# Turning x by DMA transposes in a fused attention and feed-forward layer

### What does this kernel compute?

```python
def _L0_attn_ref(x, W_qkv, b_qkv):             # 16 heads of 32, attention over the heads of one token
    qkv = (x @ W_qkv + b_qkv).reshape(B, N, 3, H, D)
    q, k, v = qkv[:, :, 0] * SCALE, softmax(qkv[:, :, 1], axis=-1), qkv[:, :, 2]
    attn = einsum('bnhd,bngd->bnhg', q, k)
    return einsum('bnhg,bngd->bnhd', attn, v).reshape(B, N, C)

def _ternary_linear(x, w):                     # weights become -1, 0 or 1
    w_q = sign(w) * (abs(w) > 0.5 * mean(abs(w)))
    rms = sqrt(sum(x * x, axis=-1, keepdims=True)) / sqrt(d)
    return (x / (rms + EPS)) @ w_q.T

xn = _layernorm(x)                             # x: (8, 1024, 512) float32
h = gelu(_ternary_linear(xn, w_up))            # w_up: (2048, 512), w_down: (512, 2048)
return x + _L0_attn_ref(xn, W_qkv, b_qkv) + _ternary_linear(h, w_down)
```

### What does the change do?

From the second group on, the sync engine issues one DMA transpose for each tile, from `xs` (128 tokens by 1024 values, 256 KB) into `xT`, with a semaphore for each of the four tiles. TensorE's turns in `down` and ScalarE's copies into `xT` are left out there; the first group keeps them. In the queue, the first two transposes stand behind the store of output tile 0, the other two behind that of tile 1, and each of these stores waits until the low halves of its two tiles are written. As `xs` has two slots, the cast of tile 2 waits for the transpose of tile 0, and that of tile 3 for tile 1.

```diff
+            def turn_x(i):
+                sp.dma_start_transpose(xT[:, :, :, i * P:(i + 1) * P].rearrange("p a c t -> p (a c) t"),
+                                       xs[:, i % 2].rearrange("p a c -> p (a c)")).then_inc(xT_in[i], 16)
...
                 for i in range(TILES):
                     sp.wait_ge(final_ready, 4 * s + i + 1)
+                    if more and i == 0:
+                        sp.wait_ge(proj_done, 12 * s + 12)
+                        sp.wait_ge(up_done, 16 * s + 16)
+                    if more and i < 2:
+                        sp.wait_ge(xlo_ready, 2 * (2 * s + i + 3))
                     sp.dma_start(out_tiles[s, i], xres[:, i]).then_inc(stored, 16)
+                    if more and i < 2:
+                        turn_x(2 * i)
+                        turn_x(2 * i + 1)
...
                 if m == 0:
-                    pe.wait_ge(xT_ready, 4 * s + i + 1)
+                    pe.wait_ge(xlo_ready, 4 * s + i + 1)
+                    wait_if_any(pe, xT_in[i], 16 * s)
...
                 if f == 0:
-                    pe.wait_ge(xT_ready, 4 * s + 4)
+                    for i in range(1, TILES):
+                        wait_if_any(pe, xT_in[i], 16 * s)
...
-                        if more and (i, g) in turned:
-                            turn_x(s + 1, turned[i, g])
...
             def x_hi(g, i):
                 act.wait_ge(xf_ready, 4 * g + i + 1)
-                wait_if_any(act, x_turned, 4 * g + max(i - 1, 0))
+                if i < 2:
+                    wait_if_any(act, xT_in[i + 2], 16 * (g - 1))
+                else:
+                    wait_if_any(act, xT_in[i - 2], 16 * g)
                 act.copy(xs[:, i % 2, 0], xf[:, i % 2]).then_inc(xhi_ready, 1)
...
                 if more:
-                    x_hi(s + 1, 0)
-                    x_hi(s + 1, 1)
-                    x_out(s + 1, 0)
-                    x_hi(s + 1, 2)
-                    x_out(s + 1, 1)
-                    x_hi(s + 1, 3)
-                    x_out(s + 1, 2)
-                    x_out(s + 1, 3)
+                    for i in range(TILES):
+                        x_hi(s + 1, i)
```

More of the change, by code:

```diff
@@ L180, in layer_kernel @@
         x_turned, xT_ready, res_ready = sem("x_turned"), sem("xT_ready"), sem("res_ready")
+        xT_in = [sem(f"xT_in{i}") for i in range(TILES)]
         proj_done, proj_out = sem("proj_done"), sem("proj_out")
@@ L254, in turn_weights, with turn_x @@
                     last.then_inc(wt_turned, 1)
[L256 to L261, removed]
+            def turn_x(i):
+                pe.wait_ge(xlo_ready, i + 1)
+                if i >= 2:
                     pe.wait_ge(xT_ready, i - 1)
@@ L364, in group @@
                     up(s, 4 * n + 3)
-                turned = {(1, 5): 0, (2, 1): 1, (2, 5): 2, (3, 1): 3}
                 for i in range(TILES):
@@ L375, in group @@
                             weigh(s, 3)
-                        if more and (i, g) in turned:
-                            turn_x(s + 1, turned[i, g])
             pe.wait_ge(consts_made, 4)
             for i in range(TILES):
-                turn_x(0, i, first=True)
+                turn_x(i)
             pe.wait_ge(xT_ready, TILES)
@@ L744, in x_hi, with x_first, x_out @@
                 act.wait_ge(xf_ready, 4 * g + i + 1)
-                wait_if_any(act, x_turned, 4 * g + max(i - 1, 0))
+                if i < 2:
+                    wait_if_any(act, xT_in[i + 2], 16 * (g - 1))
+                else:
+                    wait_if_any(act, xT_in[i - 2], 16 * g)
                 act.copy(xs[:, i % 2, 0], xf[:, i % 2]).then_inc(xhi_ready, 1)
[L748 to L752, removed]
+            def x_first(i):
+                act.wait_ge(xf_ready, i + 1)
+                if i >= 2:
+                    act.wait_ge(x_turned, i - 1)
+                act.copy(xs[:, i % 2, 0], xf[:, i % 2]).then_inc(xhi_ready, 1)
+            def x_out(i):
+                act.wait_ge(x_turned, i + 1)
                 act.copy(xT[:, :, :, i * P:(i + 1) * P],
@@ L801, in group @@
                 if more:
-                    x_hi(s + 1, 0)
-                    x_hi(s + 1, 1)
-                    x_out(s + 1, 0)
-                    x_hi(s + 1, 2)
-                    x_out(s + 1, 1)
-                    x_hi(s + 1, 3)
-                    x_out(s + 1, 2)
-                    x_out(s + 1, 3)
[L811 to L818, removed]
+                    for i in range(TILES):
+                        x_hi(s + 1, i)
+            x_first(0)
+            x_first(1)
+            x_out(0)
+            x_first(2)
+            x_out(1)
+            x_first(3)
+            x_out(2)
+            x_out(3)
             weight_hi(0)
```

### What did one profiled run look like?

The page is one execution under the profiler, slowest core; times in us unless marked ns, Lnnn a source line. Parts: engine busy times, 40 slices in busy tenths (PEclk is TensorE's granted clock), DMA queues, the critical chain, the costliest instruction groups (busy, mean ns, idle before and its releaser), DMA issues.

```text
span 1648.2 us, 54026 instructions
## 1 busy us (share of the span) xinstructions
PE 1605.8 (97%) x23616; PEld 817.6 (50%) x23616; DVE 1050.8 (64%) x1738; ACT 779.6 (47%) x944; POOL 346.0 (21%) x286
## 2 busy tenths in 40 slices
PE   0999999999999999999999999999999999999999
PEld 0655554545545455554545545455554554545454
DVE  6874765747567474774747667475774747657473
ACT  4853645536354452635536354452635536354451
POOL 2112130221312122121221312122121221312120
PEclk9999999999999999999999999999999999999999
DMA  8000000000010000000000010000000000010000
GB/s 324 2 28 27 28 15 21 22 27 28 21 34 2 27 28 27 27 15 15 28 27 28 21 34 2 27 28 28 27 9 21 27 27 28 15 40 2 27 3 27
DMA packets 21285, 49.31 MB, mean 30 GB/s; under 512 B 1488, under 2 KB 1488, under 8 KB 20560
## 3 DMA queue, kind: packets, MB, share of 16 engines
q1 hardware_dynamic: 21072, 45.88, 7.7%
HBM read 29.10 MB, written 16.78 MB: 28 GB/s over the span
## 4 chain that ended last, share of the span: by engine, by line
PE 97%; issue 1%; DVE 1%; ACT 0%; DMA 0%; POOL 0%; DVEq 0%
PE proj L278 30%; PE ud L295 27%; PE ud L334 27%; PE ov L318 5%; PE sc L307 5%; PE tp L265 2%; PE ud L344 0%; PE tp L252 0%; DMA x_next<-in_L_attn_x_dram 0%; ACT wdT L740 0%; DVE xf L514 0%; DVE parts L414 0%; PE sc L252 0%; PE ov L252 0%; DVE stats L472 0%
## 5 line engine op out<-in xcount | busy, mean ns | idle before, releaser
L278 PE MATMUL proj<-wq,xT 128*128 128x512 f16 x2304 | 530.8, 380 | 20.0 <-issue 19.8
L295 PE MATMUL ud<-xT,wuT 128*128 128x512 f16 x2048 | 473.9, 379 | 0.8 <-ACT region L766 0.8
L334 PE MATMUL ud<-wdT,region 128*128 128x512 f16 x2048 | 462.6, 379 | 0.0
L278 PEld LDWEIGHTS proj<-wq,xT 128*128 128x128 f16 x2304 | 221.1, 98 | 284.9 <-issue 26.2
L888 POOL TENSOR_TENSOR region<-region 128x512 f32<-128x512 f32 x112 | 160.3, 1431 | 811.9 <-DVE region L589 811.9
L766 ACT ACTIVATE region<-ud 128x512 f32<-128x512 f32 x256 | 152.7, 597 | 340.1 <-PE ud L295 339.4
L295 PEld LDWEIGHTS ud<-xT,wuT 128*128 128x128 f16 x2048 | 196.3, 98 | 232.9 <-ACT region L766 1.3
L334 PEld LDWEIGHTS ud<-wdT,region 128*128 128x128 f16 x2048 | 195.3, 98 | 217.6
L582 DVE SCALAR_TENSOR_TENSOR region<-region 128x1024 f16<-128x1024 f32 x128 | 156.9, 1226 | 188.4 <-ACT region L779 188.3
L624 DVE SCALAR_TENSOR_TENSOR region<-ud,hn,region 128x512 f32<-128x512 f32 x64 | 48.0, 750 | 247.2 <-PE ud L334 246.7
L520 DVE SCALAR_TENSOR_TENSOR region<-proj,ln,bias 128x512 f32<-128x512 f32 x192 | 141.7, 738 | 88.4 <-PE proj L278 88.3
(11 more groups left out here) (101 smaller groups left out, 1200.7 us busy)
## 6 DMA issues: line engine op xcount, KB each, us to landing
x_next<-in_L_attn_x_dram SPq DMA_DIRECT2D x16, 1024.0 KB, 5.2
out_dram<-region SPq DMA_DIRECT2D x64, 256.0 KB, 2.0
region<-in_L_ffn_w_up_dram SPq DMA_DIRECT2D x4, 1024.0 KB, 17.5
region<-in_L_ffn_w_down_dram SPq DMA_DIRECT2D x4, 1024.0 KB, 14.8
region<-in_L_attn_W_qkv_dram SPq DMA_DIRECT2D x4, 768.0 KB, 8.9
bias<-in_L_attn_b_qkv_dram SPq DMA_DIRECT2D x1, 768.0 KB, 12.0
```

Source lines behind the costliest of these rows:

```text
L278: last = pe.matmul(proj[n % 2][:], xT[:, part, c, i * P:(i + 1) * P], wq16[:, wpart, c, col * C:(col + 1) * C], start=(k == 0), stop=(k == ...
L295: last = pe.matmul(ud[f % 2][:], wuT[:, c, f * P:(f + 1) * P], xT[:, part, c, :], start=(c == 0 and part == 0), stop=(c == CC - 1 and part ...
L334: last = pe.matmul(ud[i % 2][:], hT[:, part, f, i * P:(i + 1) * P], wdT[:, f, :], start=(f == 0 and part == 0), stop=(f == FC - 1 and part ...
```

### How long did it take before?

| what | value |
|---|---|
| time, median of 3 runs | 1650.67 us (1649.95 to 1651.09) |
| profiled execution, own time | 1650.12 us |
| its span | 1648.2 us |
| PE busy | 1605.8 us (97%) |
| DVE busy | 1050.8 us (64%) |
| ACT busy | 779.6 us (47%) |
| POOL busy | 346.0 us (21%) |
| chain that ended last | PE 97% |
| chain, line of the turns of x | PE tp L265 2% |
| L265, 128x128 transposes | x512, median 219 ns each |
| L753, copies from `tp` to `xT` | x64, 64.7 us busy, mean 1011 ns |
| DMA queue q1 | 45.88 MB, 7.7% of 16 engines |

### What did the forecast say?

TensorE, busy for 97% of the span, was taken to bound the kernel. Removing four turns of 0.45 us in each of 15 groups gains 27 us, giving 1624 us; range 1618 to 1930 us.

### Did it help?

Run time went down by 1.3%.

The changed kernel takes 1629.34 us (1628.89 to 1630.57, 4 runs) against 1650.57 us before (4 runs of the same comparison): a ratio of 0.9873 with a 95% interval of 0.9856 to 0.989. It is 21.2 us faster; the forecast was 1624 us, in a range of 1618 to 1930 us.

The account below looks back on a forecast made before the run.

Parts of the forecast that it names:

- the reading of 0.45 us from start times: TensorE's down stretches: 3.90 us between starts with a turn, 3.45 us the stretch itself, so a turn costs about 0.45 us.
- The rival, landings too late: Transposes of x land after the next group's first up-projection needs all four tiles, so TensorE waits; slower was given 42%.
- 7 us to spare: Second pair of transposes lands near 847, 7 us before the first up-projection needs all four tiles, at 854.
- turns of 6 us in series: Pairs end at 850 and 866; TensorE waits 12 us a group, net 10 us slower, about 1804 us; slower given 42%.
- the bound at about 3 us a turn: Two xs buffers make two rounds; with 2 us of latency each, a turn of up to about 3 us fits.
- all 27 us are gained: Four turns of 0.45 us leave TensorE's stream in 15 groups and landings come in time: 27 us less, 1624 us.
- the estimate of 10.5 us for eight: From 1309 ns per 128x128 DMA transpose, eight in series make an estimated 10.5 us a turn, as slow as the rival or worse.

### Why the forecast held in direction, and where its size was off

**The main cause.** TensorE is busy for 97% of the span and runs its program in order, so what leaves its program leaves the time. Four turns of x of 0.45 us each left it in 15 of 16 groups, and the DMAs that replaced them landed in time. In the traces, the stretch from a group's first down-projection to the next group's projection takes 32.5 us before and 30.7 us after where nothing stops TensorE in it: 1.8 us, times 15 is 27 us. That is the step that made the kernel faster, and the reading of 0.45 us from start times, in place of the 0.61 us that the records of a turn span, was right.

**The rival, landings too late.** The forecast let the transposes land like a plain 256 KB store, 2.0 us after issue, with 7 us to spare; its strongest rival, turns of 6 us in series, would have made the kernel slower. No trace had shown a transposing DMA, so that it came out on this side, given a chance of 52%, is in part luck. The transposes took 3.3 us, and 1.3 us each in the queue; the spare time was 5.9 us. The step was wrong in its size and right in what follows: with the transposes replaced by copies of 32 bytes per partition the kernel took 0.9868 of the time before, and with them 0.9873, the same within the intervals. With each transpose issued three times, TensorE waited 6.4 us a group on average and the kernel took 1756.02 us, so the room is limited. The forecast had put the bound at about 3 us a turn: one transpose at about 1.3 us fits, three one after the other, about 4 us, do not.

**What failed: that all 27 us are gained.** 21.2 us were measured against a forecast of 26.7 us (1650.67 to 1624). The forecast put the cost of taking instructions out of the loop at nothing. The missing part is not in the transposes but in TensorE's own stream. In the fourth score product of a group, 128 small matmuls that take 1.22 us before, the changed kernel stops in each of the 14 rounds of its loop: the product takes up to 0.71 us longer, 4.2 us in all. The stop stands there with no transposing DMA in the kernel (6.7 us in all), and goes away when 34 transposes of the identity are put ahead of the loop, which take 1.9 us once and otherwise only move the loop's code: the product then takes 1.22 us in every group, and the code loads of the page fall from 218 to 205, the number before the change. So the place of the loop's code, which the removed instructions had shifted, causes the stop, and in that place there are 13 loads more over the 14 rounds of the loop.

That TensorE waits there for a piece of its code, in its fastest stretch, is the likeliest reading, and the load packets (q8, 16 KB each) in the traces bear it out. Three runs have the loop's code in the place with the stops: the changed kernel, and those with the transposes replaced or issued three times. In all 42 rounds of these the stop stands behind the same matmul, the 106th of 128, and a load ends within 0.5 us of the product's start; the product is 0.16 to 0.18 us longer in 18 of the 19 rounds where that load ended over 0.2 us ahead of the start, and 0.44 to 0.73 us longer in all 13 where it ended after it. In the loops of the kernel before and of those with 34 or 64 transposes of the identity ahead of the loop, the load nearest to the product starts 1.0 to 2.1 us after the product does. It is not fully shown: no run delays a load alone, and the trace does not say which engine's code a piece is.

The rest is small: the stops at the loop's jump sum to about 2.5 us after and 1.5 us before. With the code moved by 34 they became 4.4 us, so the move gained less than the 4.2 us; by time alone the moved kernel can't be told from the changed one. Why the jump costs more in one place than in another stays open.

**The price of a transpose.** The forecast named, of the Trainium skill, VectorE: DVE Perf Modes, "The three transpose paths", with 1309 ns for a 128x128 DMA transpose, and the estimate of 10.5 us for eight. The trace does not bear that estimate out: one DMA that turns eight such blocks holds the queue for 1.31 us and lands in 3.3 us. The Trainium skill, DMA: Bandwidth & Descriptors, "Latency and other measured facts", gives an effective 261 GB/s for a DMA transpose with a non-contiguous middle dimension; a window of the changed kernel shows less, 208 GB/s with two turns under way (the columns are stretch and length in us, busy time of TensorE, its weight loads, VectorE, ScalarE and GpSimd, granted clock, DMA share, GB/s):

```profile
834.60:837.20 2.60, 2.60 (x14) 1.19 (x13) 0.69 (x1) 0.00 (x0) 0.00 (x0) 1.00 1.03 208
```

From that figure of the Trainium skill 256 KB would take an estimated 1.0 us a turn; measured at the queue it is 1.3 us.

### What carries over to other kernels?

Where TensorE's program bounds a kernel, layout work that DMAs can do is worth its distance between start times on TensorE, as long as the trace has room for the landings: here 3.3 us to land, 1.3 us apiece in the queue, two rounds. Count the room before the change, as three times this work turned a gain of 21 us into a loss of 104 us (1756.02 against 1651.94). And when instructions leave a loop, look at its densest stretch for new stops of the kind "issue" and at the count of code loads: the gain read from instructions alone was 5.5 us too high (26.7 us forecast, 21.2 us measured).

### What did the runs show of the hardware that was not expected?

- A float16 transpose from SBUF to SBUF of 128 x 1024 values took 1.28 to 1.38 us in the sync engine's queue, and 3.2 to 3.5 us to landing; the page's packets under 512 B rose from 1488 to 64848, yet TensorE's time was the same as without them.
- With twelve such DMAs per group, one of six issues took over 2 us in the group looked at (2.15 us at 903.10), and 14 of 180 in the run, where with four per group none took over 1.38 us; the slowest landing took 5.4 us in place of 3.5.
- TensorE's score products, 128 small float32 matmuls in 1.22 us, are dense enough for the place of the code to show: 0.16 to 0.73 us longer in one place of the loop's code, not in two others.
- After a wait of 6.65 us TensorE's granted clock was 0.50, its lower level of 1.2 GHz, for some 6 us before it rose again, so a late landing cost more than its wait.
